# Mamba-style mixer: the prior chunks' part of the output from C.B products per chunk, instead of from a state

**Trace summary.** How to read it: one execution, slowest core, us unless ns; L and a number is a source line. 1 busy time by engine, 2 the same in 40 slices (tenths; PEclk the granted TensorE clock), 3 DMA queues, 4 the chain that set the end, 5 groups by cost and what they waited for, 6 DMA issues and landing times. The chain is left out here.

```text
span 616.9 us, 7903 instructions; the slowest of 8 cores (612.0 to 616.9 us)
## 1 busy us (share of the span) xinstructions
PE 504.9 (82%) x2552; PEld 405.6 (66%) x2552; DVE 537.9 (87%) x849; ACT 381.3 (62%) x678; POOL 362.9 (59%) x233
## 2 busy tenths in 40 slices
PE   3959698888988998888989898988998999538726
PEld 2848577767766776666767777776776787327514
DVE  2598679889989998999799979999998998699994
ACT  3936756686667767675766676678657655333541
POOL 2423344666657663866487646676664875547662
PEclk9979899999989998999899898999998999759758
DMA  7435354466457564745556546656554422816520
GB/s 223 120 119 181 116 163 136 150 218 197 163 162 224 174 186 143 242 163 163 184 179 198 177 153 190 214 163 201 166 188 137 121 86 67 258 59 179 169 70 17
DMA packets 35928, 98.93 MB, mean 160 GB/s; under 512 B 3760, under 2 KB 10288, under 8 KB 34864
## 3 DMA queue, kind: packets, MB, share of 16 engines
q1 hardware_dynamic: 35888, 98.43, 51.4%
HBM read 98.08 MB, written 0.33 MB: 160 GB/s over the span
## 5 line engine op out<-in xcount | busy, mean ns | idle before, releaser
L746 POOL TENSOR_TENSOR w_lo<-w_raw,w_hi 128x1024 fp32r<-128x1024 f32 x72 | 175.1, 2432 | 120.9 <-ACT w_hi L316 120.2
L489 DVE SCALAR_TENSOR_TENSOR conv<-bank,par,conv 128x511 f32<-128x511 f32 (+2 forms) x192 | 143.1, 745 | 14.1 <-ACT conv L324 9.6
L63 PE MATMUL bank<-x_hi,w_hi 128*128 128x512 f32 (+1 forms) x324 | 135.5, 418 | 9.5 <-DVE x_lo L594 8.9
L65 PE MATMUL bank<-x_hi,w_lo 128*128 128x512 f32 (+1 forms) x324 | 128.6, 397 | 0.0
L64 PE MATMUL bank<-x_lo,w_hi 128*128 128x512 f32 (+1 forms) x324 | 128.4, 396 | 0.0
L751 POOL TENSOR_TENSOR wo_lo<-wo_raw,wo_hi 128x512 fp32r<-128x512 f32 x62 | 83.1, 1348 | 66.0 <-ACT wo_hi L353 66.0
L329 ACT ACTIVATE conv<-conv 128x512 f32<-128x512 f32 x72 | 45.4, 630 | 83.4 <-DVE conv L489 82.6
L324 ACT ACTIVATE conv<-bank,par 128x512 f32<-128x512 f32 x64 | 49.7, 777 | 71.5 <-PE bank L65 71.5
L902 PE MATMUL bank<-x_tok,b_tok 128*128 128x128 f32 x384 | 58.5, 290 | 42.7 <-DVE x_tok L537 42.1
L902 PEld LDWEIGHTS bank<-x_tok,b_tok 128*128 128x128 f32 x384 | 50.7, 195 | 61.3 <-DVE x_tok L537 59.1
L528 DVE SCALAR_TENSOR_TENSOR scores<-scores,dt_t,cb 128x128 f32<-128x128 f32 x128 | 86.3, 714 | 0.0
(11 more groups left out here) (156 smaller groups left out, 915.2 us busy)
## 6 DMA issues: line engine op xcount, KB each, us to landing
w_raw<-in_w_tiles SPq DMA_DIRECT2D x72, 512.0 KB, 5.5
f_raw<-in_w_ffn SPq DMA_DIRECT2D x48, 448.0 KB, 4.5
wo_raw<-in_w_out SPq DMA_DIRECT2D x64, 256.0 KB, 4.6
scores<-cum_rows SPq DMA_DIRECT2D x8, 1024.0 KB, 6.0
x_tok<-in_w_ffn SPq DMA_DIRECT2D x4, 896.0 KB, 4.9
b_tok<-in_w_ffn SPq DMA_DIRECT2D x3, 896.0 KB, 4.8
f_base<-in_w_ffn SPq DMA_DIRECT2D x3, 896.0 KB, 4.9
w_raw<-in_w_ffn SPq DMA_DIRECT2D x3, 448.0 KB, 8.0
```

The source lines that it names most:

```text
L63: nc.tensor.matmul(dst, st_hi, mv_hi, start=first, stop=False)
L65: return nc.tensor.matmul(dst, st_lo, mv_hi, start=False, stop=last)
L489: return nc.vector.scalar_tensor_tensor(out=acc, in0=src[:, lo - d:lo - d + n], scalar=par, in1=acc, op0=ALU.mult, op1=ALU.add)
L746: nc.gpsimd.tensor_tensor(w_lo[m % SPLIT][:, :], w_raw[m % RAW][:, :], w_hi[m % SPLIT][:, :].bitcast(F32), ALU.subtract).then_inc(w_lo_don ...
```

**Starting point.**

| what | value |
|---|---|
| median of 3 runs | 621.48 us (620.63 to 622.71) |
| profiled execution, span of its slowest core | 616.9 us (cores 612.0 to 616.9) |
| PE busy | 504.9 us, 82% of the span |
| DVE busy | 537.9 us, 87% |
| ACT busy | 381.3 us, 62% |
| POOL busy | 362.9 us, 59% |
| mean granted PE clock of that core | 0.931 |
| 140 to 500 us, sum of nine windows: PE, DVE, ACT, POOL busy | 321.0, 336.1, 244.6, 233.8 us of 360 |
| 300 to 340 us: PE, DVE, ACT, POOL busy | 35.41, 38.85, 28.15, 27.15 us of 40 |
| 560 to 617 us: PE, DVE busy | 32.54, 47.79 us of 57 |

**Computes.**

```python
Y_diag = einsum('bzlhn,bzshn,bhzls,bzshp->bzlhp', Cc, Bc, L, xch)
decay_states = exp(A_cum[..., -1:] - A_cum)
states = einsum('bzlhn,bhzl,bzlhp->bzhpn', Bc, decay_states, xch)
...
new_states = einsum('bhzc,bchpn->bzhpn', decay_chunk, states_p)
prev = new_states[:, :-1]
Y_off = einsum('bzlhn,bzhpn,bhzl->bzlhp', Cc, prev, exp(A_cum))
Y = (Y_diag + Y_off).reshape(b, s, H, P) + hs * D[None, None, :, None]
g = Y.reshape(b, s, INTER) * silu(gate)
...
return einsum('bsi,oi->bso', out, out_proj_w)
```

**Modification.** Let P_c be the product of C (own chunk) with B of prior chunk c. The old order is C (sum over c of B_c x_c); the new one is the sum over c of (C B_c) x_c. In B's units PE no longer transposes B; it multiplies all four chunks of B by C, the own chunk as before for the scores and the three prior ones into the buffer that held token-major B (same size, now `cb_prior`). In the pair loop the three products of 128 columns per pair into the state go, and with them the ACT copy of the state and the product C x state. In their place PE does, once a quad, three products of 512 columns (`from_prior`) straight into the bank that DVE reads. That bank is the one that held the state, so the transposes of the gated rows no longer share a bank with it.

```diff
-        def b_copy(gi):
+        def cb_copy(gi):
             act.wait_ge(pe_cb, gi + 1)
-            nc.scalar.activation(b_tok[:, gi, :, :], ps_tok[:, 0:OWN]...
+            nc.scalar.activation(cb_prior[:, gi, :, :], ps_tok[:, 0:OWN]...
-        def state_copy(q):
-            act.wait_ge(pe_pair, QP * (q + 1))
-            if q >= 1:
-                act.wait_ge(pe_off, q)
-            nc.scalar.activation(state[:, :], ps_state[:, :], ACT.Copy).then_inc(state_done, 1)
...
         def add_off(q):
             dve.wait_ge(pe_off, q + 1)
-                                    ps_misc[:, :].rearrange("p (h d) -> p h d", h=HPQ),
+                                    ps_off[:, :].rearrange("p (h d) -> p h d", h=HPQ),
...
         def to_tokens(m):
             pe.wait_ge(hs_done, m + 1)
-            for c in range(PRIOR if m < G else NCH):
+            for c in range(NCH):
                 last = nc.tensor.transpose(ps_tok[:, c * P:(c + 1) * P], conv[m % 2][:, c * P:(c + 1) * P], ident[:, :])
...
         def c_dot_b(gi):
+            pe.wait_ge(hs_done, gi + 1)
             pe.wait_ge(c_done, gi + 1)
-            nc.tensor.matmul(ps_tok[:, OWN:S], conv[gi % 2][:, OWN:S], cT[:, gi, :], start=True, stop=True).then_inc(pe_cb, 1)
+            if gi >= 1:
+                pe.wait_ge(cb_prior_done, gi)
+                pe.wait_ge(cb_done, gi)
+            for c in range(NCH):
+                last = nc.tensor.matmul(ps_tok[:, c * P:(c + 1) * P], conv[gi % 2][:, c * P:(c + 1) * P], cT[:, gi, :],
+                                        start=True, stop=True)
+            last.then_inc(pe_cb, 1)
...
         def pair(j):
             if i == 0 and q >= 1:
-                pe.wait_ge(state_done, q)
                 pe.wait_ge(diag_read, q)
-            for c in range(PRIOR):
-                nc.tensor.matmul(ps_state[:, i * P:(i + 1) * P], b_tok[:, gi, c, :], xt[:, i, c, :],
-                                 start=c == 0, stop=c == PRIOR - 1)
...
-        def from_state(q):
-            pe.wait_ge(state_done, q + 1)
-            if q >= 1:
-                pe.wait_ge(gT_lo_done, q)
-            nc.tensor.matmul(ps_misc[:, :], cT[:, q * QP // PPG, :], state[:, :], start=True, stop=True).then_inc(pe_off, 1)
+        def from_prior(q):
+            pe.wait_ge(x_tok_done, QP * (q + 1))
+            if q >= 1:
+                pe.wait_ge(off_read, q)
+            else:
+                pe.wait_ge(tab_done, 1)
+            for c in range(PRIOR):
+                last = nc.tensor.matmul(ps_off[:, :], cb_prior[:, q * QP // PPG, c, :], x_tok[q % 2][:, :, c, :],
+                                        start=c == 0, stop=c == PRIOR - 1)
+            last.then_inc(pe_off, 1)
...
         def transpose_gated(q):
             pe.wait_ge(g_done, q + 1)
-            pe.wait_ge(off_read, q + 1)
+            if q >= 1:
+                pe.wait_ge(gT_lo_done, q)
```

More of the change, by code:

```diff
@@ L104, in build @@
         sh.x_tok0 = sb("x_tok0", [P, QP, NCH, P])
-        sh.b_tok = sb("b_tok", [P, G, PRIOR, P])
+        sh.cb_prior = sb("cb_prior", [P, G, PRIOR, P])
         sh.ffn_base = [t[:, :, :, :].rearrange("p i c n -> p (i c n)")[:, 0:KD * FN].rearrange("p (u n) -> p u n", u=KD)
-                       for t in (sh.x_tok0, sh.b_tok)]
+                       for t in (sh.x_tok0, sh.cb_prior)]
         sh.ld_base = [ctx.enter_context(nc.semaphore(f"f_ld{i}")) for i in range(3)]
@@ L127, in build_mixer @@
     ps_proj = sh.bank[0:2]
-    ps_tok, ps_gate, ps_state, ps_diag, ps_out, ps_misc = sh.bank[2:8]
+    ps_tok, ps_gate, ps_off, ps_diag, ps_out, ps_misc = sh.bank[2:8]
     ps_c = (ps_misc, ps_out)
@@ L141, in build_mixer @@
     scores = [sb(f"scores{i}", [P, HPG, CHUNK]) for i in range(2)]
-    state = sb("state", [P, HID])
     skip = sb("skip", [P, HID])
@@ L150, in build_mixer @@
     gT_lo = [sb(f"gT_lo{i}", [P, QP, CHUNK], F32R) for i in range(2)]
-    b_tok = sh.b_tok
+    cb_prior = sh.cb_prior
     cT = sb("cT", [P, G, CHUNK])
@@ L193, in build_mixer @@
     ctap3_done, ctap2_done, ctap1_done, cconv_done, c_done = sems("ctap3_done ctap2_done ctap1_done cconv_done c_done")
[L194 to L197, removed]
+    cb_prior_done, cb_done, x_tok_done, diff_done, exp_done, sc_done = sems(
+        "cb_prior_done cb_done x_tok_done diff_done exp_done sc_done")
+    skip_done, diag_read, off_read, y_done, sg_done, g_done, sq_done = sems(
+        "skip_done diag_read off_read y_done sg_done g_done sq_done")
     gT_hi_done, gT_lo_done, ss_done, ss_eps, rs_done, out_added = sems(
@@ L303, in _ @@
         sp.wait_ge(pe_pair, PAIRS)
+        sp.wait_ge(pe_off, QUADS)
         for i, dst in enumerate(sh.ffn_base):
@@ L338, in c_silu @@
             nc.scalar.activation(cT[:, gi, :], cT[:, gi, :], ACT.Silu).then_inc(c_done, 1)
-        def b_copy(gi):
+        def cb_copy(gi):
             act.wait_ge(pe_cb, gi + 1)
-            nc.scalar.activation(b_tok[:, gi, :, :], ps_tok[:, 0:OWN].rearrange("p (c n) -> p c n", c=PRIOR),
-                                 ACT.Copy).then_inc(b_tok_done, 1)
+            nc.scalar.activation(cb_prior[:, gi, :, :], ps_tok[:, 0:OWN].rearrange("p (c n) -> p c n", c=PRIOR),
+                                 ACT.Copy).then_inc(cb_prior_done, 1)
         def exp_scores(gi):
@@ L448, in _ @@
                 c_silu(m)
-            if j >= QP and j % QP == 0:
-                state_copy(j // QP - 1)
             if j >= QP and j % QP == QP - 1:
@@ L459, in _ @@
             if m < G:
-                b_copy(m)
+                cb_copy(m)
             if m == G - 2:
@@ L475, in _ @@
             wo_split_hi(j)
-        state_copy(QUADS - 1)
         for j in range(PAIRS - QP, WO_DVE):
@@ L505, in cb_masked @@
             dve.wait_ge(pe_cb, gi + 1)
-            dve.wait_ge(b_tok_done, gi + 1)
+            dve.wait_ge(cb_prior_done, gi + 1)
             dve.wait_ge(const_done, 1)
@@ L533, in by_token @@
             q, i = j // QP, j % QP
-            dve.wait_ge(pe_tok, G + j + 1)
+            dve.wait_ge(pe_tok, j + 1)
             if i == 0 and q >= 2:
@@ L648, in scale_table @@
             dve.wait_ge(pe_tab, 1)
-            nc.vector.tensor_copy(w_tab[:, :, :], ps_state[:, :].rearrange("p (c h) -> p c h", c=NCH)).then_inc(tab_done, 1)
+            nc.vector.tensor_copy(w_tab[:, :, :], ps_off[:, :].rearrange("p (c h) -> p c h", c=NCH)).then_inc(tab_done, 1)
             dve.wait_ge(tab_done, 1)
@@ L862, in to_tokens @@
             pe.wait_ge(hs_done, m + 1)
[L863 to L866, removed]
+            if m == G:
+                pe.wait_ge(cb_prior_done, G)
+                pe.wait_ge(cb_done, G)
+                pe.wait_ge(const_done, 1)
+            else:
                 pe.wait_ge(x_tok_done, m - G)
-            if m == 0:
-                pe.wait_ge(const_done, 1)
-            for c in range(PRIOR if m < G else NCH):
+            for c in range(NCH):
                 last = nc.tensor.transpose(ps_tok[:, c * P:(c + 1) * P], conv[m % 2][:, c * P:(c + 1) * P], ident[:, :])
@@ L886, in scale_table @@
             for c in range(NCH):
-                last = nc.tensor.transpose(ps_state[:, c * P:(c + 1) * P], wT[:, c * P:(c + 1) * P], ident[:, :])
+                last = nc.tensor.transpose(ps_off[:, c * P:(c + 1) * P], wT[:, c * P:(c + 1) * P], ident[:, :])
             last.then_inc(pe_tab, 1)
@@ L895, in pair @@
             if i == 0 and q >= 1:
-                pe.wait_ge(state_done, q)
                 pe.wait_ge(diag_read, q)
-            if j == 0:
-                pe.wait_ge(tab_done, 1)
             xt = x_tok[q % 2]
-            for c in range(PRIOR):
-                nc.tensor.matmul(ps_state[:, i * P:(i + 1) * P], b_tok[:, gi, c, :], xt[:, i, c, :],
-                                 start=c == 0, stop=c == PRIOR - 1)
             for h in range(2):
@@ L908, in pair, with transpose_gated @@
             last.then_inc(pe_pair, 1)
-        def from_state(q):
-            pe.wait_ge(state_done, q + 1)
+        def from_prior(q):
+            pe.wait_ge(x_tok_done, QP * (q + 1))
+            if q >= 1:
+                pe.wait_ge(off_read, q)
+            else:
+                pe.wait_ge(tab_done, 1)
[3 more added lines that the diff above has]
+            last.then_inc(pe_off, 1)
+        def transpose_gated(q):
+            pe.wait_ge(g_done, q + 1)
             if q >= 1:
                 pe.wait_ge(gT_lo_done, q)
-            nc.tensor.matmul(ps_misc[:, :], cT[:, q * QP // PPG, :], state[:, :], start=True, stop=True).then_inc(pe_off, 1)
-        def transpose_gated(q):
-            pe.wait_ge(g_done, q + 1)
-            pe.wait_ge(off_read, q + 1)
             for i in range(QP):
@@ L954, in _ @@
                 project_c(m + 1)
-            to_tokens(m)
             if m < G:
                 c_dot_b(m)
+            else:
+                to_tokens(m)
             if m == 2:
@@ L964, in _ @@
             if j >= QP and j % QP == 0:
-                from_state(j // QP - 1)
+                from_prior(j // QP - 1)
```

(2 more changed lines are left out.)

**Estimate beforehand.** DVE was taken as the nearer limit. Its shorter waits (8 us) and earlier convolution add (1 to 3 us), less B's stage (1 to 3 us) and some taken back by DVE's adds, made net 6 us: 615.5 us, range 609.0 to 621.5.

**Outcome.** The edit cost 2.5% of the run time.

The changed kernel took 636.38 us (median of 4 runs); the kernel before took 621.11 us over its 4 runs. One of the four runs of the changed kernel, at 648.78 us, had one die at a lower granted clock; the other three took 634.78 to 637.29 us, and the ratio of 1.0249, with a 95% interval of 1.0213 to 1.0284, is taken without it.

What follows compares the result with a forecast made beforehand.

Steps and rivals of the forecast that it cites:

- what leaves PE is a gain, at worst a hidden one: Pair loop: dropping the state's product, copy and wait saves 16 to 25 us of PE, only part on the path.
- the price of the new block: Pair loop, every fourth step: three 512-column products in a row take 6 x 0.43 + 0.16 = 2.7 us of PE.
- DVE is the nearer limit and gets back 8 us of its waits: Pair loop: DVE's 12 waits for PE's transposes shorten by 0.65 us each, 8 us, at most 15.1 us.
- without the copy of the state in ACT's order, DVE's first convolution add comes sooner and gives 1 to 3 us: Pair loop: the ACT copy had delayed DVE's first convolution add; without it, 1 to 3 us more gain.
- B's stage costs 1 to 3 us: B's stage: exchanging cheap transposes for products costs 1 to 3 us in all.
- The strongest rival that was named: Every fourth step: the block makes PE 0.5 us late, sixteen times, DVE hiding other gains; 625 us, slower overall given 0.09.

**Why the prediction was wrong.**

The prediction was 615.5 us, faster; the kernel took 636.38 us, 15.3 us more than before.

**The main cause is the granted clock of TensorE.** In the changed kernel PE stands idle for DVE's scaled tokens 2.73 and 2.59 us on average in the third and seventh step of every group of eight pairs, where it stood 1.00 and 2.01 us before. In or just behind these waits the granted clock falls to half: 61 to 79 us of the pair loop on the eight cores, against 20.5 us before. The projection behind such a wait takes 5.3 us instead of 2.8 us, DVE waits up to 3.3 us for the transposes after it, and the loop takes 450.5 us on average (457.9 us on the slowest core) instead of 440.4 us. These 10.1 us are most of what the eight profiled cores lost, 13.3 us on average (614.6 to 627.9 us); 2.8 us more were lost ahead of the loop, where the first scaled tokens came later (80.5 to 83.3 us), and 0.4 us behind it. Two unread products of 512 columns put inside that wait brought the kernel from 636.38 to 621.55 us and the half-clock time to 7 to 17 us; the same products just behind the wait gave 649.25 us, with the wait still 2.72 us and 44 to 55 us at half clock. Among the cores of one run, which all do the same work, the time at half clock and the loop go together too: 61 us with 447 us, 79 us with 458 us.

The two levels are the 1.2 and 2.4 GHz of the Trainium skill, "TensorE: Matmul & The Clock Gate", section "What's actually happening", which says that "the default state is throttled, and activity releases the throttle". The trace agrees: the clock record knows two levels, half and full, and the projection's records of 512 columns stand 0.43 us apart behind the long waits and 0.23 us apart elsewhere.

**Step: what leaves PE is a gain, at worst a hidden one.** This is the step that failed. The sum had a gain of 8 us from shorter waits of DVE (12 waits of 0.65 us) and had nothing for the granted clock. Measured in their place: from 140 to 480 us DVE's waits for PE's transposes grew from 15.1 to 20.1 us, and the loop took 10.1 us more. The prediction took the product from the state and its wait off PE, and about 0.65 us of products out of three steps of four, and asked only whether DVE would hide the saving. It did not ask what an idle PE does next. With nothing but the state products left out of the old kernel, the time rose from 621.11 to 635.79 us (2.7% by the ratio); with two of the three new products left out of the changed one, it rose from 636.38 to 650.67 us (from 2.5% to 5.0% above the kernel before). PE's idle time over eight steps hardly changed (5.5 us before, 5.9 us after, as the sum of the mean waits), but it had been spread over four steps (1.47, 1.00, 0.93 and 2.01 us) and now lies in three, with two waits above 2.5 us.

**Step: the price of the new block.** Right: 2.7 us was forecast for three 512-column products, and 2.74 us was measured. Of the wait ahead of the score products in the fifth step of a group it took a third (0.93 us on average before, 0.62 us after). The rest of it made PE later: PE's transposes ahead of the block and those behind it stand 0.8 us further apart than before (6.98 and 7.73 us before, 7.77 and 8.53 us after, in the first and the fifth step of a group). DVE did not feel it there. Its scalings of the tokens on either side of the block even moved closer, from 8.56 to 7.74 us and from 5.62 to 5.31 us (over all groups).

**Step: DVE is the nearer limit and gets back 8 us of its waits.** The first half is right, the gain is not there. With the clock held up (the unread products in place, 7 to 17 us at half clock), the loop took 438.4 us against 440.4 us before, 2.0 us less. DVE's waits for the transposes did fall, from 15.1 to 6.1 us between 140 and 480 us, but its own work filled the time: from 100 to 500 us it was busy 382 us, where it had been busy 372 us. Over the whole kernel the largest growth is in one group: the 128 subtractions from the rows of scores were busy 94.4 us, where they had been busy 76.5 us, while the group that weighs the scores fell from 86.3 to 77.0 us. Such work stretches when POOL is at work. A subtraction on the scores takes 0.34 us alone, and each of those that took over 0.6 us, up to 2.4 us, had a POOL instruction beside it nearly from end to end. The 128x448 subtraction that took 2.82 us beside POOL's splits at 301.5 us took 0.61 us alone at 317.2 us. The Trainium skill, "GPSIMD Engine Reference", section "Specifications", has the SBUF interfaces shared with VectorE, with contention for instructions of two SBUF inputs; the trace agrees for the 128x448 subtraction, which reads two inputs from SBUF. The prediction had named this loss but given it no size, and it was nearly all of the gain.

**Step: without the copy of the state in ACT's order, DVE's first convolution add comes sooner and gives 1 to 3 us.** The wait did shrink: from 140 to 480 us DVE waited 3.5 us for ACT's first part of the convolution before and 1.0 us in the changed kernel. What this alone was worth in time was not measured.

**Step: B's stage costs 1 to 3 us.** At the top of the range or a little above it. The first scaled tokens came 2.8 us later. With B's transposes put back and the clock held up, 621.55 us became 618.34 us: 3.2 us, or 3.9 us by the ratios to the kernel before. In the changed kernel PE waits 12.9 us in five waits for C's silu ahead of the B products. The kernel before had as much idle time in this place, 12.6 us ahead of the transposes (8.2 us for DVE to read the previous own-chunk product, 4.4 us for B's silu), so the sum of these waits doesn't explain the loss, and its cause inside B's stage stays open.

**The strongest rival that was named** had the time at 625 us because of the block in every fourth step. Its own terms, 0.5 us late sixteen times, make 8 us and so about 629 us. The time did end on that side, for another reason: with the block unchanged and only the wait filled, the loss in the loop was gone.

The sum, by the ratios, each to runs of the kernel before on the same chip: the change as a whole is +2.5%; with the long wait filled +0.3%; with B's transposes put back as well -0.3%. So about 2.2% (14 us) is the clock in the pair loop, 0.6% (4 us) is B's stage, and what is left is -0.3% (2 us). That last figure isn't the worth of the change at an equal clock, since the kernel that gave it also does 26 us of unread products and has less time at half clock than the kernel before (7 to 21 us for 20.5 us). Why the idle time of PE gathers in just these steps was read from the timeline (DVE's work of the second step runs beside POOL's) and not tested by itself.

**What to carry to other kernels.**

In a loop where PE waits for another engine, removing PE work can cost time: look at the granted clock and at the longest single wait, not only at the sum of the waits. Before forecasting a saving, ask whether it is taken from beside an existing wait, and which wait it will lengthen; if the clock already falls beside some waits, as it did here before the change beside waits of up to 2.4 us, a saving that lengthens them is a risk. A cheap test is to put unread products into the wait: if the granted clock rises and the kernel gets faster although it does more, the clock was the cost. They must stand ahead of what waits, since the same products behind it made this kernel slower still.

**What the runs showed of the hardware.**

- Waits of PE of 2.6 to 2.7 us on average, 3.4 us at most, between busy stretches went with 11 to 14 stretches at half clock in the loop of 16 quads. Waits of 2.4 us at most (before) went with 6 such stretches, waits of 2.2 us at most (with the fill) with 2 to 5.
- The relation between clock and time is close across cores of one run: in the changed kernel the cores with 61 us at half clock had a loop of 447 us, those with 72 us 451 us, and the one with 79 us 458 us. With one product per quad in place of three, one core had 61 us at half clock and a loop of 448 us, the other seven 109 to 116 us and loops of 470 to 472 us.
- VectorE's 128x448 subtraction with two SBUF inputs took 0.61 us alone, and 1.4 to 2.8 us with GpSimd at work all through it.
- The Trainium skill, "TensorE: Matmul & The Clock Gate", section "HAM oscillation — how this bites in real kernels", advises for a matmul of few rows, whose loop waits for DMA, to restructure the loop so that PE stays warm. Here PE waited for VectorE and the wait was filled instead, which agrees in the aim: 621.55 and 618.34 us against 636.38 us.
